# One block for both phases of a decoder layer, and three reorderings where they meet

**Profiler page.** The page is one execution under the profiler, slowest core; times in us unless marked ns, Lnnn a source line. Parts: engine busy times, 40 slices in busy tenths (PEclk is TensorE's granted clock), DMA queues, the critical chain, the costliest instruction groups (busy, mean ns, idle before and its releaser), DMA issues.

```text
span 1477.8 us, 20240 instructions
## 1 busy us (share of the span) xinstructions
PE 1408.1 (95%) x7200; PEld 1148.2 (78%) x7200; DVE 806.2 (55%) x1483; ACT 474.1 (32%) x820; POOL 325.1 (22%) x300
## 2 busy tenths in 40 slices
PE   8689999999999999855999999999999999999998
PEld 6578888888888888734888888888888888888886
DVE  4668787878787878863125334343253343423413
ACT  4415252534343443412222323223223223222221
POOL 4524444343434343400101001001020010010200
PEclk9889999999999999977999999999999999999999
DMA  6321414141424242732601102002010020020000
GB/s 224 117 98 60 139 66 151 67 147 69 142 71 128 80 131 79 277 123 85 218 1 33 35 0 68 0 0 68 0 39 28 0 68 0 0 68 0 29 0 29
DMA packets 61245, 108.45 MB, mean 73 GB/s; under 512 B 10144, under 2 KB 10272, under 8 KB 61216
## 3 DMA queue, kind: packets, MB, share of 16 engines
q1 hardware_dynamic: 61216, 108.07, 22.2%
HBM read 74.49 MB, written 33.55 MB: 73 GB/s over the span
## 4 chain that ended last, share of the span: by engine, by line
PE 52%; DMA 1%; DVE 0%; issue 0%; POOL 0%; SPq 0%; POOLq 0%; DVEq 0%
PE pdn L1427 8%; PE pup L1427 8%; PE pup L1428 8%; PE pdn L1429 8%; PE pup L1429 8%; PE pdn L1428 8%; PE acc L275 1%; PE acc L221 1%; DMA wd_l<-w_scratch 1%; PE acc L236 0%; PE acc L237 0%; PE acc L265 0%; PE acc L264 0%; PE acc L244 0%; PE acc L252 0%
## 5 line engine op out<-in xcount | busy, mean ns | idle before, releaser
L1549 DVE TENSOR_TENSOR hid_l<-hid,hid_h 128x512 fp32r<-128x512 f32 x128 | 94.5, 739 | 427.4 <-ACT hid_h L1517 427.3
L1516 ACT ACTIVATE hid<-pup,bup_s 128x512 f32<-128x512 f32 x128 | 88.2, 689 | 521.6 <-PE pup L1429 521.6
L1427 PE MATMUL pup<-x_h,w_h 128*128 128x512 f32 x512 | 204.5, 399 | 6.9 <-PEq L485 6.9
L1427 PE MATMUL pdn<-wd_h,hid_h 128*128 128x512 f32 x512 | 205.7, 402 | 3.1 <-DMA wd_l<-w_scratch 3.1
L1428 PE MATMUL pup<-x_h,w_l 128*128 128x512 f32 x512 | 203.1, 397 | 0.0
L1429 PE MATMUL pup<-x_l,w_h 128*128 128x512 f32 x512 | 203.0, 396 | 0.0
L1429 PE MATMUL pdn<-wd_l,hid_h 128*128 128x512 f32 x512 | 202.7, 396 | 0.0
L1428 PE MATMUL pdn<-wd_h,hid_l 128*128 128x512 f32 x512 | 202.6, 396 | 0.0
L1427 PEld LDWEIGHTS pup<-x_h,w_h 128*128 128x128 f32 x512 | 96.7, 189 | 30.3 <-issue 7.3
L1427 PEld LDWEIGHTS pdn<-wd_h,hid_h 128*128 128x128 f32 x512 | 96.2, 188 | 25.8 <-issue 3.5
L1429 PEld LDWEIGHTS pup<-x_l,w_h 128*128 128x128 f32 x512 | 96.5, 189 | 23.7
(11 more groups left out here) (201 smaller groups left out, 2580.9 us busy)
## 6 DMA issues: line engine op xcount, KB each, us to landing
w_scratch<-pc_hl SPq DMA_DIRECT2D x32, 512.0 KB, 3.6
pc_w<-in_ss SPq DMA_DIRECT2D x64, 128.0 KB, 3.0
pc_q<-in_qs SPq DMA_DIRECT2D x32, 256.0 KB, 2.8
x_tok<-in_x SPq DMA_DIRECT2D x8, 1024.0 KB, 5.3
x_scratch<-x_tok SPq DMA_DIRECT2D x8, 1024.0 KB, 10.4
x_raw<-x_scratch SPq DMA_DIRECT2D x8, 1024.0 KB, 5.6
out<-z_out SPq DMA_DIRECT2D x30, 256.0 KB, 2.1
x_raw<-in_xT SPq DMA_DIRECT2D x7, 1024.0 KB, 8.3
```

Of the source, the lines that this page charges most:

```text
L1427: nc.tensor.matmul(dst, lh, rh, start=first, stop=False)
L1516: nc.scalar.activation(hid[:, f % 2, :], pup[f % 2][:, :], ACT.Relu, bias=bup_s[:, f:f + 1])
L1549: return nc.vector.tensor_tensor(dst, a, hi.bitcast(F32), ALU.subtract)
```

**Starting point.**

| What | Value |
| --- | --- |
| Time before, median of 3 runs | 1477.0 us |
| Profiled execution, its own time | 1479.69 us |
| Its span on the core | 1477.8 us |
| TensorE busy | 1408.1 us (95%) |
| VectorE, ScalarE, GpSimd busy | 806.2, 474.1, 325.1 us |
| TensorE in 625 to 635 us | 0.00 us busy |
| TensorE in 665 to 670 us | 0.00 us busy |
| TensorE in 680 to 690 us | 3.43 us busy |
| HBM traffic over the span | 108.45 MB, mean 73 GB/s |

**Reference program.**

```python
# x (8, 512, 512), ctx_2048 (8, 64, 512), mask (8, 64)
x = _layernorm(x + _L0_attn_ref(x, wqkv, wg, wo, gn_weight, gn_bias))
x = _layernorm(x + _L0_xattn_ref(x, ctx_2048, mask))
x = _layernorm(x + _L0_ffn_ref(x, ...))

def _L0_xattn_ref(hidden_states, memory_tokens, memory_mask):
    scores = einsum('bsd,bmd->bsm', hidden_states, memory_tokens) * scale
    attn = softmax(where(memory_mask[:, None, :], scores, -1e30))
    return einsum('bsm,bmd->bsd', attn, memory_tokens)   # 0 where no token is valid

def _L0_ffn_ref(x1, ...):                # H = 2048
    w_up = ((w_up_q - 7.5) * repeat(w_up_scale, 64, axis=1)).T
    x2 = relu(x1 @ w_up + b_up + x1 @ w_up_lora_a @ w_up_lora_b)
    w_down = ((w_down_q - 7.5) * repeat(w_down_scale, 64, axis=1)).T
    return x2 @ w_down + b_down + x2 @ w_down_lora_a @ w_down_lora_b
```

**Change tried.** Each phase hands back one program per engine, and a single block runs the two after each other on every engine, with no end of a block between them. Buffers of the second phase that lie over buffers of the first are taken over behind a wait on the semaphore of their last reader: the down weights are cut into four buffers, each loaded behind a wait of its own, and the first `down` waits for the reads of the PSUM banks that it takes. The context of row 0 is loaded before the up weights, and both now behind the store that stood between them. In `last_row` the first two transposes of x2 move behind the third chunk of the output projection, the other two behind the fourth; VectorE's residuals follow that order. Row 7's normalisation moves behind the first two relus of the second phase, and with it the store of x1.

```diff
+        block = stack.enter_context(nc.Block())
+
+        @block.sync
+        def _(sp):
+            retention.sync(sp)
+            ffn.sync(sp)
...
 # retention_phase, sync
                 if proj:
                     for i in range(NP):
-                        if not more and i == NP - 1:
-                            sp.wait_ge(g_done, NP * B)
-                            sp.wait_ge(v_done, NC * B)
-                            sp.wait_ge(stock.stored, 16 * NF)
-                            for k in range(NK):
-                                for a, w in enumerate((w1_h, w1_l)):
-                                    sp.dma_start(w[:, k, :].rearrange("p (f c) -> p f c", f=4).bitcast(F32),
-                                                 wsc[4 * k:4 * k + 4, a].rearrange("f p c -> p f c")).then_inc(up_in, 16)
                         turn(i)
                 if proj and not more:
                     sp.wait_ge(t_done, 2 * NP * B)
                     sp.wait_ge(s_done, (NC - 1) * B)
                     memory.load_context(sp, 0, ctxT, ctx_in, mask)
-                if not proj:
-                    sp.wait_ge(stock.stored, 16 * 2 * NF)
-                    sp.wait_ge(memory.x1_in, 16)
+                    sp.wait_ge(g_done, NP * B)
+                    sp.wait_ge(v_done, NC * B)
+                    sp.wait_ge(stock.stored, 16 * NF)
+                    for k in range(NK):
+                        for a, w in enumerate((w1_h, w1_l)):
+                            sp.dma_start(w[:, k, :].rearrange("p (f c) -> p f c", f=4).bitcast(F32),
+                                         wsc[4 * k:4 * k + 4, a].rearrange("f p c -> p f c")).then_inc(up_in, 16)
 # retention_phase, tensor, last_row
-                project_out(b, 0)
+                for c in range(NC - 1):
+                    project_out(b, c)
                 memory.transpose_x2(pe, 0, 0)
                 memory.transpose_x2(pe, 0, 1)
-                project_out(b, 1)
+                project_out(b, NC - 1)
                 memory.transpose_x2(pe, 0, 2)
                 memory.transpose_x2(pe, 0, 3)
-                project_out(b, 2)
-                project_out(b, 3)
 # retention_phase, scalar, last_row (and, in ffn_rows, behind the first two relus: sh.normalise(act, B - 1))
-                normalise(b)
 # retention_phase, vector, last_row
                 residual(b, 0)
+                residual(b, 1)
+                row_stats(b, 0)
+                residual(b, 2)
                 memory.x2_lo(dve, 0, 0)
                 memory.x2_lo(dve, 0, 1)
-                residual(b, 1)
-                row_stats(b, 0)
-                memory.x2_lo(dve, 0, 2)
-                memory.x2_lo(dve, 0, 3)
-                residual(b, 2)
                 row_stats(b, 1)
                 row_stats(b, 2)
                 residual(b, 3)
+                memory.x2_lo(dve, 0, 2)
+                memory.x2_lo(dve, 0, 3)
                 layer_norm(b, link)
 # ffn_rows
-        wd_h, wd_l = sb("wd_h", [P, NF, D], F32R), sb("wd_l", [P, NF, D], F32R)
+        wd = [sb("wd0", [P, 2, 4, D], F32R)]
...
+        wd += [sb(f"wd{n}", [P, 2, 4, D], F32R) for n in range(1, NF // 4)]
...
+            def load_wd(sp, n):
+                for a in range(2):
+                    sp.dma_start(wd[n][:, a, :, :].bitcast(F32),
+                                 wsc[NF + 4 * n:NF + 4 * n + 4, a].rearrange("f p c -> p f c")).then_inc(wd_in[n], 16)
...
+                    sp.wait_ge(sh.stored, 16 * 2 * NF)
                     sp.dma_start(bup_s[:, :], bup).then_inc(z_free[0], 16)
                     sp.dma_start(bdn_s[:, :], bdn.to_broadcast([P, D])).then_inc(z_free[1], 16)
-                    for f in range(0, NF, 4):
...
+                    load_wd(sp, 0)
+                    sp.wait_ge(sh.o_done, NC * B)
+                    load_wd(sp, 1)
+                    sp.wait_ge(sh.x1_done, B)
+                    sp.dma_start(x1s[B - 1].rearrange("(c p) n -> p c n", p=P), sh.x_tok[:, :, :]).then_inc(sh.x1_out, 16)
+                    load_wd(sp, 2)
+                    load_wd(sp, 3)
...
 # ffn_rows, tensor, down
-                if f == 0 and not first_row(b):
+                if f == 0 and first_row(b):
+                    pe.wait_ge(sh.pas_read, pass_base(B - 1) + NP)
+                    pe.wait_ge(sh.o_read, NC * B)
+                elif f == 0:
                     pe.wait_ge(pdn_free, NC * b)
```

More of the change, by code:

```diff
@@ L17 @@
 from concourse import mybir
+from collections import namedtuple
 from contextlib import ExitStack
@@ L155, in __init__ @@
         self.x_h, self.x_l = sb("x_h", [P, NK, S], F32R), sb("x_l", [P, NK, S], F32R)
+        self.sem = sem
         self.cst, self.half = sb("cst", [P, 3 * P]), sb("half", [P, NC])
+        self.bn6, self.pad = sb("bn6", [P, NC, 6]), sb("pad", [P, 1])
+        self.ln_mv, self.ln_ve, self.ln_rs = sb("ln_mv", [P, NC, 2]), sb("ln_ve", [P, NC]), sb("ln_rs", [P, NC])
+        self.ln_nm, self.ln_nb = sb("ln_nm", [P, NC]), sb("ln_nb", [P, NC])
         self.acc = stack.enter_context(nc.psum_tensor("acc", [P, 2, 512], F32))
         self.up_in, self.const_in, self.x1_out = sem("up_in"), sem("const_in"), sem("x1_out")
+        self.lnrs_done, self.x1_done = sem("lnrs_done"), sem("x1_done")
+        self.o_done, self.o_read, self.pas_read, self.stored = (
+            sem("o_done"), sem("o_read"), sem("pas_read"), sem("pc_stored"))
+        self.nc = nc
         with nc.sbuf_tensor("q_T", [P, NP, S], F32) as self.q_T, nc.sbuf_tensor("k_T", [P, NP, S], F32) as self.k_T, \
@@ L167, in __init__, with normalise @@
         sb("qk_tok_place", [P, NC, 2, NH, HD])
+    def normalise(self, act, b):
+        act.wait_ge(self.lnrs_done, b + 1)
+        for c in range(NC):
+            last = self.nc.scalar.activation(self.x_tok[:, c, :], self.x_tok[:, c, :], ACT.Identity,
+                                             bias=self.ln_nb[:, c:c + 1], scale=self.ln_rs[:, c:c + 1])
+        last.then_inc(self.x1_done, 1)
 class Memory:
@@ L387, in decoder_kernel, with _ @@
         sh = Shared(nc, stack)
-        retention_phase(nc, sh, xT, x, ctxT, ctx_in, mask, wqkT, wvgT, woT, gnw, gnb, tab, consts, x1s, qs, ss, ls, wsc)
-        ffn_rows(nc, sh, ctxT, ctx_in, mask, bup, bdn, wsc, x1s, out)
+        retention = retention_phase(nc, sh, xT, x, ctxT, ctx_in, mask, wqkT, wvgT, woT, gnw, gnb, tab, consts, x1s, qs, ss,
+                                    ls, wsc)
+        ffn = ffn_rows(nc, sh, ctxT, ctx_in, mask, bup, bdn, wsc, x1s, out)
+        block = stack.enter_context(nc.Block())
[3 more added lines that the diff above has]
+            ffn.sync(sp)
+        @block.tensor
+        def _(pe):
+            retention.tensor(pe)
+            ffn.tensor(pe)
+        @block.scalar
+        def _(act):
+            retention.scalar(act)
+            ffn.scalar(act)
+        @block.vector
+        def _(dve):
+            retention.vector(dve)
+            ffn.vector(dve)
+        @block.gpsimd
+        def _(pool):
+            retention.gpsimd(pool)
+            ffn.gpsimd(pool)
+Programs = namedtuple("Programs", "sync tensor scalar vector gpsimd")
 LK = 64 + R
@@ L398, with __init__ @@
 class Stock:
-    def __init__(self, nc, sb, sem, qs, ss, ls, wsc):
+    def __init__(self, nc, sb, sem, stored, qs, ss, ls, wsc):
         self.nc, self.qs, self.ss, self.ls, self.wsc = nc, qs, ss, ls, wsc
@@ L410, in __init__ @@
         self.q_in, self.s_in, self.l_in = sem("pc_q_in"), [sem(f"pc_s_in{i}") for i in range(NP)], sem("pc_l_in")
-        (self.st_hi, self.st_lo, self.l_done, self.scaled, self.summed, self.hi_done, self.lo_done, self.stored) = (
-            sem(f"pc_{x}") for x in ("st_hi", "st_lo", "l_done", "scaled", "summed", "hi_done", "lo_done", "stored"))
+        self.stored = stored
+        (self.st_hi, self.st_lo, self.l_done, self.scaled, self.summed, self.hi_done, self.lo_done) = (
+            sem(f"pc_{x}") for x in ("st_hi", "st_lo", "l_done", "scaled", "summed", "hi_done", "lo_done"))
     def at(self, b, i):
@@ L490, in pb @@
             return stack.enter_context(nc.psum_tensor(name, shape, F32))
-        def sem(name):
-            return stack.enter_context(nc.semaphore(name))
+        sem = sh.sem
+        stock = Stock(nc, sb, sem, sh.stored, qs, ss, ls, wsc)
         w1_h, w1_l, x_tok, x_raw, x_h, x_l = sh.w1_h, sh.w1_l, sh.x_tok, sh.x_raw, sh.x_h, sh.x_l
@@ L510, in retention_phase @@
         gn_s = sb("gn_s", [P, 2, NP])
-        pad = sb("pad", [P, 1])
-        bn6 = sb("bn6", [P, NC, 6])
+        bn6, pad, ln_mv, ln_ve, ln_rs, ln_nm, ln_nb = (sh.bn6, sh.pad, sh.ln_mv, sh.ln_ve, sh.ln_rs, sh.ln_nm,
+                                                       sh.ln_nb)
         mv = sb("mv", [P, 2])
@@ L516, in retention_phase @@
         ab_b = sb("ab_b", [P, 1])
-        ln_mv, ln_ve, ln_rs = sb("ln_mv", [P, NC, 2]), sb("ln_ve", [P, NC]), sb("ln_rs", [P, NC])
-        ln_nm, ln_nb = sb("ln_nm", [P, NC]), sb("ln_nb", [P, NC])
```

(52 more changed lines are left out.)

**Predicted.** The prediction took TensorE, busy 95% of the span, to set the time, so closing its gaps shortens the end. 8.5 + 21.8 - 2 = 28 us less gave 1448.5 us, between 1441 and 1457.

**Effect.** Faster: a run takes 2.3% less time than it did.

| | before | after |
| --- | --- | --- |
| Time, median | 1477.65 us (1476.48 to 1478.86, 4 runs) | 1444.09 us (1442.86 to 1445.11, 4 runs) |
| Profiled execution, its own time | 1479.69 us | 1445.11 us |
| Its span on the core | 1477.8 us | 1443.0 us |
| TensorE busy | 1408.1 us (95%) | 1393.9 us (97%) |

The ratio is 0.9772, with a 95% interval of 0.9756 to 0.9789: 33.6 us less. The forecast was 1448.5 us, 1441 to 1457.

What follows compares the result with a forecast made beforehand.

Steps and rivals of the forecast that it cites:

- The context ahead of the up weights: Ahead of the context's scores: the 12.0 us wait shrinks, scores start near 628 in place of 635.8; 8.5 us gained.
- The full clock that the forecast half hoped for: At the context's scores: up to 2 us more if the clock, half at 635 to 640, doesn't fall.
- From the output projection to the second step: Three chunks fill the 6.8 us x2 wait, no block end, down weights early: first down ends 21.8 us earlier.
- What is given back: Where the phases meet: x_tok and row 1's x1 queue later, landing about when wanted; 2 us lost for both.
- The way to slower: Where the phases meet: late x_tok and x1 both hold TensorE some 15 us, dropping the clock: 1481 us; slower 0.04.

**Why the prediction was right, and what it left out.**

**The main cause.** The kernel became 33.6 us faster mostly because TensorE lost its waits where the two phases meet: from just ahead of the context's scores to the second phase's second step (the `up` behind its first `down`) it needs 29.7 us less (622.51 to 676.26 after, 622.76 to 706.16 before). Another 9.5 us come from a matmul pace that no line of the change aims at, and 4.6 us were given back at row 1's x1. 29.7 + 9.5 - 4.6 is 34.6 us, the difference of the spans but for 0.2 us.

**The context ahead of the up weights: forecast 8.5 us, measured 8.1.** The forecast let the context go out ahead of the 8 MB of up weights, so that TensorE's 12.0 us wait for it would shrink. The scores started at 627.60, forecast near 628, and from the last matmuls ahead of the wait to the output projection it took 30.9 us in place of 39.0. The full clock that the forecast half hoped for was not kept: the scores still run at 0.63 us a matmul, the half-clock duration, behind 4.0 us of idleness. With the old order of transfers put back alone, TensorE waited 12.8 us again and reached the transposes of x2 8.4 us later; the time was 1450.2 us.

**From the output projection to the second step: forecast 21.8 us, measured 21.6** (44.4 us, 661.73 to 706.16, became 22.9, 653.41 to 676.26). The forecast filled the wait for x2 with three chunks of the output projection and dropped the end of the block and the late down weights. It has three parts. With the last row's old order put back alone, the wait for x2 was back at 6.74 us, the first `up` came 7.1 us later, and the time was 1450.7 us. With the two blocks put back alone, 4.68 and 3.44 us of waiting and half clock returned, the second step came 11.9 us later, and the time was 1450.8 us. The remaining 2.6 us or so are most likely row 7's normalisation, which no longer stands ahead of the end of the phase (the wait at the block's end was 6.94 us with it and 4.68 without); that part was not tried by itself, and gains taken back one at a time need not add up.

**What is given back: forecast 2 us, measured 5.4.** The forecast named two late transfers, x_tok for row 7's residual and row 1's x1. Both came late. The first residual held the third chunk of the output projection by 0.82 us, because x_tok was asked for only at 654.6, behind the up weights and a store. Row 1's x1 came later than "about when its transposes want it": TensorE waited 2.79 us and went on at half clock, and that row took 101.1 us where the next took 96.5: 4.6 us. The 0.82 us is inside the 21.6 above. When the two blocks were put back, the wait for x1 was gone and the part behind the second step took 4.5 us less, so that much of the 11.9 us is lost again at that transfer: TensorE got there earlier, and the chain of store, weight loads and reload behind row 7's normalisation didn't get shorter by as much. With the order of the transfers or of the last row put back alone, TensorE still waited 2.6 and 3.0 us: the normalisation stands behind the second phase's own first relus, so this chain starts when TensorE does.

**What the forecast left out: the matmul pace, 9.5 us.** It took the second phase from its second step on as it was. But the change also moves buffers: seven small tensors now lie ahead of x2, the down weights are four tiles, and the PSUM banks stand in another order. 452 matmuls in 100 us became 457, at full granted clock and with no gap in either. Moving the hidden layer by 448 unused bytes in the kernel before made its down projection alone faster, and the kernel 7.0 us shorter (1470.0 us, ratio 0.9953, 0.9939 to 0.9967). Moving it by 64 bytes in the changed kernel slowed twelve of sixteen `down` steps, from between 0.227 and 0.231 us a matmul to between 0.232 and 0.234. Putting two blocks, the order of the transfers or the last row's order back left the pace at 457. So for the down projection it is the place of the buffers in SBUF, not the block, the code or the order. The up projection brings about half of the 9.5 us (from start to start in row 3, `up` went from 44.95 to 44.34 us and `down` from 45.25 to 44.65), and for it the evidence is weaker: moving x2 by 288 bytes in the kernel before gave 3.0 us, only about half of the `up` steps got the new pace, and the move of its PSUM banks was not tried by itself.

**The range.** The forecast of the time came as close as it did partly by luck, since the missing term and the late transfers pull opposite ways. Without the pace the kernel would have come out at about 1453.6 us (1444.1 + 9.5), 5 us above the forecast but within 1441 to 1457; with the pace and without the loss at row 1's x1 it would have been about 1439.5 (1444.1 - 4.6), below the range. The way to slower, late transfers that hold TensorE for 15 us each, was the right mechanism at about a third of its size or less.

**What to carry to other kernels.**

Where two phases meet, put work that is ready behind the wait that lasts longest, and let each buffer be taken over behind its own last reader; but follow the transfers that the earlier engine will ask for, since 4.5 of the 11.9 us gained by the single block were lost at a reload that was not moved up with it. When tiles move, compare the pace of matmuls in a stretch without gaps before crediting the time to the schedule: 448 unused bytes were worth 7 us here, about a fifth of what the whole change brought. A forecast for a change that declares or splits tiles should hold a term, or a wider range, for that.

**What the runs showed of the hardware that I had not expected.**

The pace of back-to-back 128x512 matmuls on fp32r operands depends on where the moving operand lies in SBUF against the stationary one: 0.226 to 0.231 us a matmul at a distance (the moving operand's place minus the stationary one's) of 0 modulo 512 bytes, 0.232 to 0.234 at 448, 0.231 to 0.234 at 384, 0.233 to 0.234 at 32, all at full granted clock; at 320 it was 0.228 to 0.230 in the changed kernel, and 0.233 to 0.234 in about half of the steps of another run. These are `down` steps but for the distances of 32 and 320. For `down`, neither operand's own place decides it: the same hidden layer is fast with one buffer of down weights and slow with another, and the same buffer is slow or fast with the hidden layer moved by 64 bytes. Five distances on two kinds of steps don't give the rule, the modulus of 512 is only the one by which I sorted them, and the `up` steps that differed among themselves at 320 bytes in the kernel before with x2 moved show that something else has a part in it.

The Trainium skill, page "TensorE: Matmul & The Clock Gate", section "Step-by-step: what each phase is for", says that TensorE has two independent read ports on SBUF and that "Loading the next tile's weights doesn't steal SBUF read bandwidth from the running matmul." If loading therefore never held up the running matmul, the place of one operand against the other should not matter. Here it changed the pace by 1 to 3%, and the measurement decides; whether and where the two reads meet, no run here shows.
